# Attention over a graph: the running sum of eight messages, on TensorE or on the vector engine

## The chip, the cores and the metric

The kernel runs on one core of one Trainium2 chip. The metric is the device time of one launch in microseconds (us), the median of several runs. A core has five engines with instruction queues of their own: TensorE (PE in the profile; PEld is its loading of weights), VectorE (DVE), ScalarE (ACT), GpSimd (POOL) and SyncE (SP). They work side by side and meet at semaphores. SBUF is the core's memory, 128 partitions wide; TensorE writes its sums into PSUM.

## The reference, cut to what matters

Four layers of a graph network alternate with four feed-forward layers. The change touches the first graph layer alone, an attention over incoming edges:

```python
q = (nfeat @ Wq.T).reshape(n, 8, 32) / SCALING
k = (nfeat @ Wk.T).reshape(n, 8, 32)
v = (nfeat @ Wv.T).reshape(n, 8, 32)
attn = einsum('ehd,ehd->eh', k[src], q[dst]) + attn_bias
m = segment_max(attn, dst, n)
a = exp(attn - m[dst])
s = segment_sum(a, dst, n)
out = segment_sum(v[src] * (a / s[dst])[:, :, None], dst, n)
return out.reshape(n, 256) @ Wo.T
```

There are 3125 nodes and 103125 edges, sorted by their target node. All values are fp32.

## The kernel before

The program is a row of phases (`build_program`), with a barrier of all engines between two of them. `front_phase` makes q, k and v and sorts the nodes; `attention_phase` computes `out` without the division; `overflow_phase` takes the edges that a node has beyond its 64 slots; the phase `wo` divides and multiplies by `Wo`; the other layers follow.

In `attention_phase` a tile is 128 nodes, one per partition. A tile's edges are worked through in bodies of `R = 8` edges per node. The loop over bodies is unrolled by `SETS = 4`, so that each of the four bodies of a turn has its own buffers; here there are 116 bodies, 29 turns. What one body `b` (buffer `k = b % 4`, half `v = b % 2`) does, engine by engine:

- POOL issues eight gathers (L1998), each of 128 rows of k and v, 2 KB a row, into `got[k]`. It waits until ACT has written the indices (`index_ready`) and DVE has read the values of the body that had the buffer before (`released[k]`).
- DVE multiplies the gathered keys by q (L2110), sums over the 32 numbers of each head (L2113; the edge's bias is the 33rd), takes the maximum over the eight edges and the old maximum (L2118, into the tail of `out[k]`, the `peak`), and subtracts it (L2120). Then it waits for ACT's exponentials, which lie in PSUM, and multiplies the gathered values by them into `msg[k]` (L2123). A message row has `MSG` = 8 x 33 = 264 numbers, the 33rd of each head being the weight itself.
- ACT takes the exponentials (L2026), the old maximum for the next body (L2029), the factor `keep[k]` by which the old sum shrinks (L2030) and the weights as the 33rd numbers of `msg[k]` (L2031, which raises `keep_ready`), and then prepares later bodies (L2013, L2015, L2008).
- PE adds the eight rows of `msg[k]` in PSUM, by eight matmuls with the identity `ident` (L2045), and raises `summed`.
- DVE's `merge` runs `LAG = 2` bodies late: in body `b` it waits for `summed` of body `b - 2`, multiplies the sum before by `keep` (L2095) and adds PE's sum from PSUM (L2098), into that body's `out`. After the loop two merges are left over.
- SP stores `out[k]` (L1969) when `out_ready` says that it is merged. A `drain` on DVE waits until what it has issued is written; the merge has one between its two instructions and one at its end.

Before the loop, DVE's `plan` works out how many bodies there are and which tile each belongs to, while POOL gathers the rows of q (L1983).

Of the kernel before, what the change touches and what calls it, by code (L numbers as in the profile page):

```python
# [15 lines left out]
ALU = mybir.AluOpType  # L16
ACT = mybir.ActivationFunctionType
AX = mybir.AxisListType

P = 128  # L20
# [1444 lines left out]

R = 8
SETS = 4
LAG = 2
SLOTS = 64
MAIN = SLOTS // R  # L1470

# [12 lines left out]
HEADS = 8  # L1484
HD = F // HEADS
MSG = HEADS * (HD + 1)
# [413 lines left out]
def attention_phase(nc, name, a, perm, main_bodies, edges, kv_dram, q_dram, state_dram):  # L1900
# [3 lines left out]
    with ExitStack() as ctx:  # L1904
# [4 lines left out]
        index = [s.sb(f"index{k}", [P, R], i32) for k in range(SETS)]  # L1909
        prod = [s.sb(f"prod{v}", [P, R, HEADS, HD + 1]) for v in range(2)]  # L1910

        msg = [s.sb(f"msg{k}", [P, R, HEADS, HD + 1]) for k in range(SETS)]

        score = [s.sb(f"score{v}", [P, R + 1, HEADS]) for v in range(2)]
        keep = [s.sb(f"keep{k}", [P, HEADS]) for k in range(SETS)]
        out = [s.sb(f"out{k}", [P, STATE]) for k in range(SETS)]
        peak = [out[k][:, MSG:STATE] for k in range(SETS)]
        ident = s.sb("ident", [P, P])
        number = s.sb("number", [P, ALL_BODIES])
        ones = s.sb("ones", [P, TILES])  # L1920
        ends = s.sb("ends", [P, TILES])
# [5 lines left out]
        tile_of = s.sb("tile_of", [P, ALL_BODIES], i32)  # L1927
        piece_of = s.sb("piece_of", [P, ALL_BODIES], i32)
        groups = s.sb("groups", [P, 1], i32)
        p_msg = [s.ps(f"p_msg{k}", [P, 512]) for k in range(SETS)]  # L1930
        p_both = [s.ps(f"p_both{v}", [P, 512]) for v in range(2)]
        p_q = [p_both[v][:, 0:F] for v in range(2)]
        p_weight = [p_both[v][:, F:F + R * HEADS] for v in range(2)]
        const_loaded = s.sem("const_loaded")
        number_set = s.sem("number_set")
        plan_ready = s.sem("plan_ready")
        q_loaded = s.sem("q_loaded")
# [5 lines left out]
        shifted = s.sem("shifted")  # L1943
        weights_ready = s.sem("weights_ready")
        keep_ready = s.sem("keep_ready")
        summed = s.sem("summed")
        out_ready = s.sem("out_ready")
        stored = s.sem("stored")
        all_stored = s.sem("all_stored")
# [3 lines left out]
        def group_count(eng):  # L1953
            return eng.value_load(groups[0:1, 0:1], min_val=1, max_val=TILES * MAIN // SETS)

        with nc.Block() as block:

            @block.sync
            def _(sp):
                sp.dma_start(ident[:], a["ident"]).then_inc(const_loaded, 16)  # L1960
                sp.wait_ge(plan_ready, 1)
                with sp.Fori(0, group_count(sp)) as g:
                    for k in range(SETS):
                        b = g * SETS + k
                        t = sp.value_load(tile_of[0:1, bass.ds(b, 1)], min_val=0, max_val=TILES)
                        sp.wait_ge(out_ready, b + (LAG + 1))

                        sp.wait_ge(stored, 16 * b + 16 * SETS)
                        sp.dma_start(state_dram[bass.ds(t * P, P), :], out[k][:]).then_inc(stored, 16)  # L1969
                sp.wait_ge(stored, group_count(sp) * (16 * SETS) + 16 * SETS)  # L1970
                sp.sem_inc(all_stored, 1)

            @block.gpsimd
            def _(pool):
                pool.iota(number[:], [[1, ALL_BODIES]], base=0, channel_multiplier=0, allow_small_or_imprecise_dtypes=True)
                pool.drain().then_inc(number_set, 1)
                for k in range(SETS):
                    pool.sem_inc(released[k], 1)
                pool.sem_inc(stored, 16 * SETS)
                pool.sem_inc(summed, LAG)  # L1980
                pool.sem_inc(keep_ready, 1)
                for k in range(TILES):
                    pool.indirect_dma_start(out=q[:, k, :], out_offset=None, in_=q_dram,  # L1983
                                            in_offset=rows_at(perm[:, k, NODE:NODE + 1])).then_inc(q_loaded, 16)

                def wait_apart(sem, value):


                    pool.wait_ge(sem, value)
                    pool.sem_inc(pool_waited, 1)  # L1990

                wait_apart(plan_ready, 1)
                with pool.Fori(0, group_count(pool)) as g:
                    for k in range(SETS):
                        wait_apart(index_ready, g * SETS + (k + 1))
                        wait_apart(released[k], g + 1)
                        for r in range(R):
                            pool.indirect_dma_start(out=got[k][:, r, :], out_offset=None, in_=kv_dram,  # L1998
                                                    in_offset=rows_at(index[k][:, r:r + 1])).then_inc(gathered[k], 16)

            @block.scalar
            def _(act):
                def piece(b):
                    return act.value_load(piece_of[0:1, bass.ds(b, 1)], min_val=0, max_val=TILES * MAIN - 1)

                def find_index(b, k):
                    at = piece(b)
                    act.activation(index[k][:], source[:, bass.ds(at * R, R), 0], ACT.Copy).then_inc(index_ready, 1)  # L2008

                def stage(b, v):  # L2010

                    at = piece(b)
                    act.activation(p_q[v].rearrange("p (a n) -> p a n", a=1), q[:, bass.ds(at // MAIN, 1), :],  # L2013
                                   ACT.Copy, scale=SCALE)
                    act.activation(prod[v][:, :, :, HD], bias[:, bass.ds(at * R, R), 1:EDGE], ACT.Copy).then_inc(staged, 1)  # L2015

                act.wait_ge(plan_ready, 1)
                for k in range(SETS):
                    find_index(k, k)
                act.wait_ge(q_loaded, 16 * TILES)  # L2020
                stage(0, 0)
                with act.Fori(0, group_count(act)) as g:
                    for k in range(SETS):
                        b, v = g * SETS + k, k % 2
                        act.wait_ge(shifted, b + 1)
                        act.activation(p_weight[v], score[v][:, 0:R, :].rearrange("p r h -> p (r h)"),  # L2026
                                       ACT.Exp).then_inc(weights_ready, 1)

                        act.activation(score[1 - v][:, R, :], peak[k], ACT.Identity, bias=first[:, bass.ds(b + 1, 1)])  # L2029
                        act.activation(keep[k][:], score[v][:, R, :], ACT.Exp)  # L2030
                        act.activation(msg[k][:, :, :, HD], score[v][:, 0:R, :], ACT.Exp).then_inc(keep_ready, 1)  # L2031
                        stage(b + 1, 1 - v)
                        find_index(b + SETS, k)

            @block.tensor
            def _(pe):
                pe.wait_ge(const_loaded, 16)
                pe.wait_ge(plan_ready, 1)
                with pe.Fori(0, group_count(pe)) as g:
                    for k in range(SETS):  # L2040
                        b = g * SETS + k
                        pe.wait_ge(released[k], g + 2)
                        pe.wait_ge(keep_ready, b + 2)
                        for r in range(R):
                            last = nc.tensor.matmul(p_msg[k][:, 0:MSG], ident[:],  # L2045
                                                    msg[k][:, r].rearrange("p h d -> p (h d)"),
                                                    start=(r == 0), stop=(r == R - 1))
                        last.then_inc(summed, 1)

            @block.vector  # L2050
            def _(dve):
# [3 lines left out]
                def plan():  # L2055
                    every = [P, ALL_BODIES, TILES]
                    dve.memset(ones[:], 1.0)
                    dve.memset(score[0][:, R, :], -BIG)
                    for k in range(SETS):
                        dve.memset(out[k][:], 0.0)  # L2060
                        dve.memset(keep[k][:], 0.0)
                    for k in range(SETS - LAG, SETS):
                        dve.memset(p_msg[k][:, 0:MSG], 0.0)
                    dve.drain()
                    dve.tensor_tensor_scan(ends[:], ones[:], main_bodies[:], 0.0, ALU.mult, ALU.add)
                    dve.drain()
# [21 lines left out]
                def by_head(ap):  # L2088
                    return ap[:, 0:MSG].rearrange("p (h d) -> p h d", h=HEADS)

                def merge(k, count):

                    of = out[k % SETS]
                    dve.wait_ge(summed, count)
                    dve.tensor_tensor(by_head(of), by_head(out[(k - 1) % SETS]),  # L2095
                                      over(keep[k % SETS][:], [P, HEADS, HD + 1], "p (h a) -> p h a", a=1), ALU.mult)
                    dve.drain()
                    dve.tensor_tensor(of[:, 0:MSG], of[:, 0:MSG], p_msg[k % SETS][:, 0:MSG], ALU.add)  # L2098
                    dve.drain().then_inc(out_ready, 1)

                plan()
                with dve.Fori(0, group_count(dve)) as g:
                    for k in range(SETS):
# [16 lines left out]
                        dve.tensor_tensor(score[v][:], score[v][:], over(peak[k], [P, R + 1, HEADS], "p (a h) -> p a h", a=1),  # L2120
                                          ALU.subtract).then_inc(shifted, 1)
                        dve.wait_ge(weights_ready, b + 1)
                        dve.tensor_tensor(msg[k][:, :, :, 0:HD], values,  # L2123
                                          over(p_weight[v], wide, "p (r h a) -> p r h a", h=HEADS, a=1),
                                          ALU.mult).then_inc(released[k], 1)
                        merge(k - LAG, b + 1)
                total = group_count(dve) * SETS
                for late in range(LAG):
                    merge(late - LAG, total + (late + 1))


def overflow_phase(nc, name, perm, counts, edges_dram, kv_dram, q_dram, state_dram):
# [818 lines left out]
```

## Time and profile before

| what | us |
|---|---|
| median of 3 runs | 4272.67 (4272.11 to 4276.84) |
| the profiled execution | 4277.55 |
| its span, first to last instruction | 4276.1 |
| busy in it: PE, DVE, POOL, ACT | 3056.7, 2474.0, 1429.9, 1122.8 |
| the attention phase, from the first gather to the last merge | about 225 to 1407 |

An engine's busy time counts the instructions that compute or issue gathers, not waits or register work. A group of instructions is named by its line; "idle before" is the time in which the engine stood still just ahead of the group's instructions, and the arrow names what ended the wait. "issue" means that nothing which the profile shows was waited for.

### The profile page before, as it was taken

The page shows a single profiled execution, that of the slowest core. Times are in us where ns is not written, and L with a number is a line of the kernel's source. Part 1 is how long each engine was busy: PE and PEld are TensorE (multiplying, and loading weights), DVE is VectorE, ACT ScalarE, POOL GpSimd, SP SyncE. Part 2 cuts the span into 40 slices and gives each one's busy share as a digit, 9 for nine tenths or more (in the row PEclk, how much of TensorE's full clock was granted, in tenths as well). Part 3 has the DMA queues.
Part 4 walks back from the last instruction along what each step waited for, and adds up shares of the span by engine and source line. Part 5 has one row for each costly group of instructions (what it writes and reads, how often), then busy time and mean ns, then how long its engine had stood idle before and what let it go on. Part 6 is the DMA issues. An engine that isn't in the chain of part 4 may idle for free. (4 is left out here: it accounts for less than half of the span.)

```text
span 4276.1 us, 51012 instructions
## 1 busy us (share of the span) xinstructions
PE 3056.7 (71%) x15205; PEld 2509.5 (59%) x15205; DVE 2474.0 (58%) x4282; ACT 1122.8 (26%) x2246; POOL 1429.9 (33%) x1393
## 2 busy tenths in 40 slices
PE   4345655565665548658898589999749985699598
PEld 2234444443444336548888467777648874588486
DVE  8468888888888354369999641111336655133343
ACT  1111111111111122215555333333225541000121
POOL 4677777777777254336000000000000000001233
PEclk8667777778777769979999779999879997899799
DMA  3477777777777533335344420000174443645333
GB/s 96 144 204 222 224 224 222 224 224 223 224 223 221 182 128 64 61 96 220 149 175 184 167 91 13 12 12 6 50 143 144 128 127 104 242 165 174 109 65 53
DMA packets 289833, 613.00 MB, mean 143 GB/s; under 512 B 52204, under 2 KB 195696, under 8 KB 279760
## 3 DMA queue, kind: packets, MB, share of 16 engines
q0 software_dynamic: 105584, 294.01, 25.3%
q1 hardware_dynamic: 166800, 267.12, 18.3%
q10 hardware_dynamic: 17360, 50.80, 4.0%
q8 instruction: 43, 0.70, 0.1%
q14 instruction: 46, 0.38, 0.0%
HBM read 437.46 MB, written 176.95 MB: 144 GB/s over the span
## 5 line engine op out<-in xcount | busy, mean ns | idle before, releaser
L2045 PE MATMUL gnn_p_msg<-gnn_msg,gnn_ident 128*128 128x264 f32 x1856 | 683.5, 546 | 565.4 <-DVE gnn_msg L2123 565.4
L1998 POOL DMA_INDIRECT gnn_got<-kv,gnn_index x928 | 879.5, 948 | 282.9 <-issue 282.9
L2045 PEld LDWEIGHTS gnn_p_msg<-gnn_msg,gnn_ident 128*128 128x128 f32 x1856 | 508.4, 281 | 740.5 <-issue 613.0
L2502 PE MATMUL tables_p_pair<-tables_spread,tables_hot 128*128 128x100 f32 x3328 | 395.5, 278 | 18.7 <-DVE tables_spread L2476 18.7
L2502 PEld LDWEIGHTS tables_p_pair<-tables_spread,tables_hot 128*128 128x128 f32 x3328 | 380.8, 193 | 32.8 <-DVE tables_spread L2476 32.8
L2110 DVE TENSOR_TENSOR gnn_prod<-gnn_got,gnn_p_both 128x2048 f32<-128x2048 f32 x116 | 265.3, 2287 | 159.1 <-DMA gnn_got<-kv,gnn_index 159.1
L737 DVE SCALAR_TENSOR_TENSOR ffn_acc<-ffn_pC,ffn_gates,ffn_acc 128x256 f32<-128x256 f32 x200 | 88.9, 480 | 395.2 <-PE ffn_pC L588 395.2
L2783 PE MATMUL gnn_p_sum<-gnn_hs,gnn_edge 128*128 x2500 | 287.4, 278 | 35.0 <-DVE gnn_edge L2813 34.5
L2783 PEld LDWEIGHTS gnn_p_sum<-gnn_hs,gnn_edge 128*128 128x128 f32 x2500 | 284.3, 194 | 39.4 <-issue 39.1
L1141 PE MATMUL ffn_pA<-ffn_hw,ffn_slabs 128*128 128x256 f32 x1250 | 274.9, 382 | 33.0 <-DMA ffn_beta<-in_L_ffn_beta 33.0
L508 ACT ACTIVATE ffn_h<-ffn_pA,ffn_hb,ffn_hs 128x384 f32<-128x384 f32 (+1 forms) x320 | 197.8, 618 | 352.1 <-PE ffn_pA L558 352.1
L2123 DVE TENSOR_TENSOR gnn_msg<-gnn_got,gnn_p_both 128x2048 f32<-128x2048 f32 x116 | 265.3, 2287 | 34.1 <-ACT gnn_p_both L2026 34.1
L2113 DVE TENSOR_REDUCE gnn_score<-gnn_prod 128x64 f32<-128x2112 f32 x116 | 272.9, 2353 | 8.6
L1141 PEld LDWEIGHTS ffn_pA<-ffn_hw,ffn_slabs 128*128 128x128 f32 x1250 | 238.1, 191 | 65.7 <-DMA ffn_beta<-in_L_ffn_beta 33.4
L2813 DVE SCALAR_TENSOR_TENSOR gnn_edge<-gnn_steep,gnn_cell 128x1152 f32<-128x1152 f32 (+1 forms) x150 | 190.5, 1270 | 130.1 <-PE gnn_p_sum L2783 78.9
L2026 ACT ACTIVATE gnn_p_both<-gnn_score 128x64 f32<-128x64 f32 x116 | 26.4, 228 | 900.7 <-DVE gnn_score L2120 900.7
L2474 DVE TENSOR_TENSOR tables_hot<-tables_low_c,tables_iota 128x1024 f32<-128x1024 f32 x208 | 253.3, 1218 | 0.0
L1030 POOL DMA_INDIRECT by_expert<-ffn_xn,ffn_place_i x100 | 98.2, 982 | 363.3 <-DVEq L1312 332.5
L2759 ACT ACTIVATE gnn_steep<-gnn_number,gnn_minus 128x1152 f32<-128x1152 f32 (+1 forms) x150 | 177.4, 1184 | 149.2 <-DVEq L2815 113.8
L148 POOL MEMSET h_epsb<- 128x1 f32 x1 | 0.1, 99 | 633.6 <-POOLq L51 633.6
L588 PE MATMUL ffn_pC<-ffn_wc,ffn_h 128*128 128x256 f32 x800 | 190.1, 395 | 3.9 <-DVE ffn_acc L726 3.9
L558 PE MATMUL ffn_pA<-ffn_all_xT,ffn_wa 128*128 x640 | 181.8, 438 | 0.0
(414 smaller groups left out, 4662.4 us busy)
## 6 DMA issues: line engine op xcount, KB each, us to landing
weight_table<-tables_weight_slab SPq DMA_DIRECT2D x13, 3200.0 KB
count_table<-tables_count_row SPq DMA_DIRECT2D x13, 3200.0 KB
ffn_slabs<-weight_table SPq DMA_DIRECT2D x25, 1600.0 KB, 6.8
gnn_cell<-count_table ACTq DMA_DIRECT2D x50, 576.0 KB, 3.8
state<-gnn_out SPq DMA_DIRECT2D x116, 136.0 KB
ffn_xs<-by_expert SPq DMA_DIRECT2D x60, 260.0 KB, 3.3
gnn_got<-kv,gnn_index POOLq DMA_INDIRECT x928, 3.7
ffn_x<-x SPq DMA_DIRECT2D x20, 640.0 KB, 5.3
```

The lines of the kernel that those rows point to most:

```text
L508: act.activation(to[:, m, t0 * P:t1 * P], pA[:, j % 4, 0:(t1 - t0) * P], hidden_act[layer][0], bias=hb[layer][:, e, m:m + 1], scale=scale) ...
L588: last = nc.tensor.matmul(pC[:, t * F:(t + 1) * F], last_h[:, k, t * P:(t + 1) * P], wc[:, e, k, :], start=(k == 0), stop=(k == KC - 1))
L1141: last = nc.tensor.matmul(pA[j % 2][:, 0:F], slabs[:, j % SLABS, b * P:(b + 1) * P], hw[:, b, :], start=(b == 0), stop=(b == TILES - 1))
L1998: pool.indirect_dma_start(out=got[k][:, r, :], out_offset=None, in_=kv_dram, in_offset=rows_at(index[k][:, r:r + 1])).then_inc(gathered[k] ...
L2045: last = nc.tensor.matmul(p_msg[k][:, 0:MSG], ident[:], msg[k][:, r].rearrange("p h d -> p (h d)"), start=(r == 0), stop=(r == R - 1))
L2110: dve.tensor_tensor(prod[v][:, :, :, 0:HD], keys, over(p_q[v], wide, "p (a h d) -> p a h d", a=1, h=HEADS), ALU.mult)
L2113: dve.tensor_reduce(score[v][:, 0:R, :].rearrange("p r h -> p (r h)"), prod[v][:].rearrange("p r h d -> p (r h) d"), AX.X, ALU.add)
L2123: dve.tensor_tensor(msg[k][:, :, :, 0:HD], values, over(p_weight[v], wide, "p (r h a) -> p r h a", h=HEADS, a=1), ALU.mult).then_inc(relea ...
L2474: dve.tensor_tensor(hot[c % AHEAD][:], across_tiles(low_c[:, at], CHUNK, P), counting(CHUNK, P), ALU.is_equal)
L2502: last = nc.tensor.matmul(at, hot[c % AHEAD][:, r, :], spread[c % AHEAD][:, r, :], start=True, stop=True)
L2783: last = nc.tensor.matmul(p_sum[:, to:to + C], of[:, b * P:(b + 1) * P], rhs.rearrange("p a d -> p (a d)"), start=False, stop=False)
L2813: dve.scalar_tensor_tensor(edge[v][:, 0:w], steep[v][:, 0:w], 1.0, cell[k][:, 0:w], ALU.min, ALU.mult).then_inc(edge_ready, 1)
```

## The change

PE has no part in the running sum any more. DVE adds the eight rows of a body's `msg` itself: it adds the second half to the first (4 rows of 264 numbers, 1056 at once), then again (2 rows, 528), then again (1 row, 264), each time in place, and adds what is left to the kept sum in `out[k]`. It does that in the body itself and not two bodies later, so `LAG`, the semaphore `summed` and the two late merges go; DVE waits for `keep_ready` of its own body ahead of the multiply by `keep`. `msg` shrinks from four buffers to two, `ident` and the PSUM tiles `p_msg` go, as does most of the clearing in `plan`. SP waits for the body whose `out` it stores.

```diff
-LAG = 2
...
-        msg = [s.sb(f"msg{k}", [P, R, HEADS, HD + 1]) for k in range(SETS)]
+        msg = [s.sb(f"msg{v}", [P, R, HEADS, HD + 1]) for v in range(2)]
...
-        ident = s.sb("ident", [P, P])
...
-        p_msg = [s.ps(f"p_msg{k}", [P, 512]) for k in range(SETS)]
...
             def _(sp):
-                sp.dma_start(ident[:], a["ident"]).then_inc(const_loaded, 16)
...
-                        sp.wait_ge(out_ready, b + (LAG + 1))
+                        sp.wait_ge(out_ready, b + 1)
...
-                pool.sem_inc(summed, LAG)
...
-                        act.activation(msg[k][:, :, :, HD], score[v][:, 0:R, :], ACT.Exp).then_inc(keep_ready, 1)
+                        act.activation(msg[v][:, :, :, HD], score[v][:, 0:R, :], ACT.Exp).then_inc(keep_ready, 1)
...
-            @block.tensor
-            def _(pe):
-                pe.wait_ge(const_loaded, 16)
-                pe.wait_ge(plan_ready, 1)
-                with pe.Fori(0, group_count(pe)) as g:
-                    for k in range(SETS):
-                        b = g * SETS + k
-                        pe.wait_ge(released[k], g + 2)
-                        pe.wait_ge(keep_ready, b + 2)
-                        for r in range(R):
-                            last = nc.tensor.matmul(p_msg[k][:, 0:MSG], ident[:],
-                                                    msg[k][:, r].rearrange("p h d -> p (h d)"),
-                                                    start=(r == 0), stop=(r == R - 1))
-                        last.then_inc(summed, 1)
...
-                    for k in range(SETS):
-                        dve.memset(out[k][:], 0.0)
-                        dve.memset(keep[k][:], 0.0)
-                    for k in range(SETS - LAG, SETS):
-                        dve.memset(p_msg[k][:, 0:MSG], 0.0)
+                    dve.memset(out[SETS - 1][:, 0:MSG], 0.0)
...
-                def merge(k, count):
-
-                    of = out[k % SETS]
-                    dve.wait_ge(summed, count)
-                    dve.tensor_tensor(by_head(of), by_head(out[(k - 1) % SETS]),
-                                      over(keep[k % SETS][:], [P, HEADS, HD + 1], "p (h a) -> p h a", a=1), ALU.mult)
-                    dve.drain()
-                    dve.tensor_tensor(of[:, 0:MSG], of[:, 0:MSG], p_msg[k % SETS][:, 0:MSG], ALU.add)
-                    dve.drain().then_inc(out_ready, 1)
+                def halve(rows, k, n):
+
+                    flat = rows[:].rearrange("p r h d -> p (r h d)")
+                    to = flat[:, 0:n * MSG] if n > 1 else out[k][:, 0:MSG]
+                    dve.drain()
+                    if n > 1:
+                        dve.tensor_tensor(to, flat[:, 0:n * MSG], flat[:, n * MSG:2 * n * MSG], ALU.add)
+                        return
+                    dve.tensor_tensor(flat[:, 0:MSG], flat[:, 0:MSG], flat[:, MSG:2 * MSG], ALU.add)
+                    dve.drain()
+                    dve.tensor_tensor(to, to, flat[:, 0:MSG], ALU.add)
...
-                        dve.tensor_tensor(msg[k][:, :, :, 0:HD], values,
+                        dve.tensor_tensor(msg[v][:, :, :, 0:HD], values,
                                           over(p_weight[v], wide, "p (r h a) -> p r h a", h=HEADS, a=1),
                                           ALU.mult).then_inc(released[k], 1)
-                        merge(k - LAG, b + 1)
-                total = group_count(dve) * SETS
-                for late in range(LAG):
-                    merge(late - LAG, total + (late + 1))
+                        dve.wait_ge(keep_ready, b + 2)
+                        dve.tensor_tensor(by_head(out[k]), by_head(out[(k - 1) % SETS]),
+                                          over(keep[k][:], [P, HEADS, HD + 1], "p (h a) -> p h a", a=1), ALU.mult)
+                        for n in (R // 2, R // 4, R // 8):
+                            halve(msg[v], k, n)
+                        dve.drain().then_inc(out_ready, 1)
```

## Rows read from the trace of the kernel before

**Rows 1.** Busy time by stretch: us, each engine, granted clock, DMA share, GB/s.
```profile
core 0: us, PE busy (x) PEld busy (x) DVE busy (x) ACT busy (x) POOL busy (x), PEclk, DMA share, GB/s
225.00:1407.00 1182.00, 683.45 (x1856) 508.37 (x1856) 954.45 (x816) 222.45 (x843) 879.47 (x928) 0.75 0.75 220
1407.00:1425.00 18.00, 0.00 (x0) 0.00 (x0) 2.17 (x4) 0.00 (x0) 10.17 (x12) 0.60 0.73 248
1425.00:1435.00 10.00, 7.23 (x23) 5.61 (x24) 2.96 (x6) 1.24 (x1) 7.87 (x8) 0.50 0.49 154
```
**Rows 2.** Groups by line, 225 to 1407 us: count, busy us, mean ns, idle before.
```profile
L1998 POOL DMA_INDIRECT gnn_got<-kv,gnn_index x928 | 879.5, 948 | 282.9 <-issue 282.9
...
L2045 PE MATMUL gnn_p_msg<-gnn_msg,gnn_ident 128*128 128x264 f32 x1856 | 683.5, 546 | 565.4 <-DVE gnn_msg L2123 565.4
...
L2110 DVE TENSOR_TENSOR gnn_prod<-gnn_got,gnn_p_both 128x2048 f32<-128x2048 f32 x116 | 265.3, 2287 | 159.1 <-DMA gnn_got<-kv,gnn_index 159.1
L2098 DVE TENSOR_TENSOR gnn_out<-gnn_out,gnn_p_msg 128x264 f32<-128x264 f32 x118 | 50.7, 429 | 8.8
L2095 DVE TENSOR_TENSOR gnn_out<-gnn_out,gnn_keep 128x264 f32<-128x264 f32 x118 | 50.3, 426 | 4.3 <-PE gnn_p_msg L2045 3.3 <-issue 1.0
```
**Rows 3.** One line alone, L1998 and L2110: ns min/median/max, first and last start.
```profile
L1998 POOL DMA_INDIRECT gnn_got<-kv,gnn_index x928: 942/949/963, 225.1 to 1386.2; - x186
...
L2110 DVE TENSOR_TENSOR gnn_prod<-gnn_got,gnn_p_both x116: 2286/2287/2290, 237.6 to 1391.3; 128x2048 f32<-128x2048 f32 x116
```
**Rows 4.** Timeline 636 to 649 us: start, us, instruction, idle before it.
```profile
636.89 0.43 DVE L2098 TENSOR_TENSOR gnn_out<-gnn_out,gnn_p_msg 128x264 f32<-128x264 f32 x1
...
638.56 2.29 DVE L2110 TENSOR_TENSOR gnn_prod<-gnn_got,gnn_p_both 128x2048 f32<-128x2048 f32 x1 [1.23 <-DMA gnn_got<-kv,gnn_index]
...
643.44 0.28 DVE L2118 TENSOR_REDUCE gnn_out<-gnn_score 128x8 f32<-128x72 f32 x1 [0.17 <-issue]
...
644.33 2.29 DVE L2123 TENSOR_TENSOR gnn_msg<-gnn_got,gnn_p_both 128x2048 f32<-128x2048 f32 x1 [0.29 <-ACT gnn_p_both L2026]
...
644.52 0.30 ACT L2031 ACTIVATE gnn_msg<-gnn_score 128x64 f32<-128x64 f32 x1
...
646.53 0.43 DVE L2095 TENSOR_TENSOR gnn_out<-gnn_out,gnn_keep 128x264 f32<-128x264 f32 x1
...
647.03 0.43 DVE L2098 TENSOR_TENSOR gnn_out<-gnn_out,gnn_p_msg 128x264 f32<-128x264 f32 x1
```
**Rows 5.** The loop's own line (DVEq is DVE's sequencer), 636 to 640 us.
```profile
L2102 DVEq ALU_OP  x1: 40/40/40, 637.4 to 637.4; - x1
...
L2102 DVEq FUSED_REGOPS  x1: 63/63/63, 637.8 to 637.8; - x1
```
**Rows 6.** Two lines of the front phase that read two SBUF tensors.
```profile
L1517 DVE TENSOR_TENSOR front_edge_pen<-front_edge_slot,front_edge_degree x5: 491/491/493, 134.3 to 172.4; 128x320 f32<-128x320 f32 x5
...
L1524 DVE TENSOR_TENSOR edges<-edges,front_edge_pen x5: 2824/2825/2826, 143.9 to 177.7; 128x2560 f32<-128x2560 f32 x5
```
**Rows 7.** Timeline of the front phase, 149 to 159 us: additions and a gather.
```profile
155.21 2.83 DVE L1524 TENSOR_TENSOR edges<-edges,front_edge_pen 128x2560 f32<-128x2560 f32 x1 [7.51 <-DMA edges<-in_edges,perm]
155.36 3.49 POOL L1508 DMA_INDIRECT edges<-in_edges,perm  x1 [0.30 <-issue]
...
158.11 0.49 DVE L1517 TENSOR_TENSOR front_edge_pen<-front_edge_slot,front_edge_degree 128x320 f32<-128x320 f32 x1
```
**Rows 8.** Timeline of the table phase, 1943 to 1950 us: products and a gather.
```profile
1943.31 1.22 DVE L2474 TENSOR_TENSOR tables_hot<-tables_low_c,tables_iota 128x1024 f32<-128x1024 f32 x1
1943.38 1.97 POOL L2438 DMA_INDIRECT right<-xt,tables_right_at  x1 [0.30 <-issue]
...
1944.60 0.57 DVE L2476 TENSOR_TENSOR tables_spread<-tables_spread,tables_w_c 128x400 f32<-128x400 f32 x1
```
**Rows 9.** Timeline of the first gather, the first product and the last merge.
```profile
225.05 0.94 POOL L1998 DMA_INDIRECT gnn_got<-kv,gnn_index  x1 [0.30 <-issue]
...
237.60 2.29 DVE L2110 TENSOR_TENSOR gnn_prod<-gnn_got,gnn_p_both 128x2048 f32<-128x2048 f32 x1 [28.84 <-DMA gnn_got<-kv,gnn_index]
...
1405.47 0.43 DVE L2095 TENSOR_TENSOR gnn_out<-gnn_out,gnn_keep 128x264 f32<-128x264 f32 x1 [3.34 <-PE gnn_p_msg L2045]
1405.98 0.43 DVE L2098 TENSOR_TENSOR gnn_out<-gnn_out,gnn_p_msg 128x264 f32<-128x264 f32 x1
```

More of the change, by code:

```diff
@@ L1933, in attention_phase @@
         p_weight = [p_both[v][:, F:F + R * HEADS] for v in range(2)]
-        const_loaded = s.sem("const_loaded")
         number_set = s.sem("number_set")
@@ L1945, in attention_phase @@
         keep_ready = s.sem("keep_ready")
-        summed = s.sem("summed")
         out_ready = s.sem("out_ready")
```

## The prediction

> **What bounds the kernel now.** I read the views from coarse to fine. The stretches first: the attention phase runs from about 225 to 1407 us, 1182 us of a span of 4276.1, and every phase ends at a barrier, so what this phase loses or gains arrives at the end in full [rows 1]. TensorE is busy for 683 us of it and VectorE (DVE) for 954 [rows 1], yet neither sets the pace. The groups by line show who does: DVE idles 159.1 us ahead of the first product of a body, and the releaser is the gather's DMA [rows 2]. GpSimd (POOL) issues 928 gathers, eight for each of 116 bodies, 0.948 us each with 282.9 us of "issue" between them, that is 0.305 us each [rows 2]; it never waits for anybody. The view of one line gives the pace: (1386.2 - 225.1) / 927 = 1.2525 us per gather, 10.02 us per body; the first products start (1391.3 - 237.6) / 115 = 10.03 us apart [rows 3]. So POOL's issuing is the bound, and DVE follows it.
>
> How much room has DVE? Of its 159.1 us idle, 28.84 are the start of the phase [rows 9], so (159.1 - 28.84) / 115 = 1.13 us per body. TensorE's sums, which the change removes, lie beside both: DVE waits for them once, 3.3 us, at the very end [rows 2, 9].
>
> **The change, part by part.**
>
> TensorE's eight matmuls per body go (1856 of 546 ns in all [rows 2]). They are not on the path, so removing them saves only the 3.3 us wait at the end and the two late merges behind the loop, which the end computed below contains. Their absence costs nothing afterwards either: TensorE already stands idle between the phases and starts the next one at half its clock (granted 0.60 with no matmul, then 0.50 [rows 1]), the lower of its two levels, 1.2 GHz; it will do the same after a longer idle time.
>
> DVE's merge was: multiply the kept sum (L2095, 426 ns), add the PSUM sum (L2098, 429 ns) [rows 2]. Now it is the same multiply, then additions of 1056, 528 and 264 elements and one more of 264 into the kept sum, all fp32 with both inputs in SBUF, each behind a drain. The durations come from the trace's own additions of this kind: 320 elements take 491 ns, 2560 take 2825 [rows 6]; the slope is 2334 / 2240 = 1.042 ns an element over a fixed 158 ns. That gives 1.258 + 0.708 + 0.433 + 0.433 us. The 264-element rows say 0.426 and 0.429 instead of 0.433 [rows 2]; I take 0.43 for the two, in all 2.83 us. The bounds are narrow: 2 per cent either way, 7 us over the phase.
>
> The gaps. Behind a drain the next DVE instruction starts 0.07 us after the end of the one before: L2095 646.53 + 0.426 to L2098 at 647.03 [rows 2, 4]. There are four such gaps now, one before.
>
> Between bodies DVE's wait for the gather hid the loop's own work; that cover goes. With a drain and two waits that are long satisfied, DVE needs 0.17 us (L2118 [rows 4]); I take that for three of four bodies. At the fourth the loop turns: the kept sum is done at 636.89 + 0.43 = 637.32, the counter at 637.4, the registers of the next turn at 637.8 + 0.06 [rows 4, 5]. I add 0.09 for the waits and the start and get 0.63 us. The mean is (3 x 0.17 + 0.63) / 4 = 0.285 us. The ends: 0.07 everywhere (a bare drain) or 0.63 everywhere.
>
> The new wait for keep_ready ahead of the multiply waits for nobody: ScalarE's last exponential of the body starts at 644.52 and takes 0.30 us, while the product ahead of the multiply ends at 646.6 [rows 4]. If that cover failed, the whole DVE queue behind it would stand, and after it the released gather buffers; 1.8 us is a wide margin. SyncE's store now waits for its own body's sum, with three bodies until its buffer is needed again, more than 30 us. Ten memsets of the plan go and one comes; the first gather is started by POOL's own queue, with the usual 0.30 us in front [rows 9], so I take nothing for it, at most 2 us of gain.
>
> The DVE chain of one body: from the first product to the multiply 646.53 - 638.56 = 7.97 us [rows 4]; multiply 0.426; four gaps 0.29; additions 2.83; edge 0.285. Sum 11.80 us, against POOL's 10.02. **The bound moves to DVE.** The first product starts at 237.60 as now [rows 9], so the last addition ends at 237.60 + 116 x 11.80 - 0.29 = 1606.1. Now the last one ends at 1405.98 + 0.43 = 1406.4 [rows 9]. Difference: +199.7 us.
>
> One thing could spoil this sum, the gathers themselves. A gather that starts while DVE adds from two SBUF inputs is held: started at 155.36 under an addition that ended at 158.04, it took 3.49 us instead of 0.95 and ended 0.81 after the addition [rows 7]. The table stage shows the same in series: 1.97 us under a DVE product of 1.22 us [rows 8]. All five instructions of the new merge have two SBUF inputs. A gather is let in as soon as a gap opens, needs some 0.82 us from there, 0.30 us pass, and the next one asks 0.13 us after its start (0.95 - 0.82), so 1.25 us later. Held for the whole 1056-element addition (1.26 us at worst), it is let in at that one's end; 1.25 us later the next falls on the end of the third addition (0.07 + 0.71 + 0.07 + 0.43 = 1.28) and is held for 0.03. So POOL loses at most about 1.3 us per body and needs 11.3 us, still under DVE's 11.80. The gathers run up to four bodies ahead; DVE does not wait for them.
>
> The other direction: does DVE wait for a gather in progress? In the same rows no: the held gather is let in at 158.04 and works until 158.85, while DVE's next two-input addition starts at 158.11, 0.07 after the one before, and the same at 1944.60 [rows 7, 8]. The Trainium skill ("SBUF — State Buffer", the section on the two sides of the memory) says more: it describes the port pair that VectorE shares with GpSimd as an exclusive lock, "the loser fully blocks", held for the whole instruction by whichever came first. The held gathers agree with that; the DVE starts at 158.11 and 1944.60 do not. What it would do here is the third rival below.
>
> **The rivals.**
> 1. POOL stays the bound, at a worse pace: every two-input instruction holds a gather for its whole length. 10.02 + 0.43 + 2.83 = 13.28 us a body, 1.48 over the DVE chain, +172 us on my forecast: 4644. For it: the held gathers. Against it: the spacing worked out above; and DVE's gaps let a gather in each time.
> 2. Not slower. The flat halves lie side by side, and the additions could run at several elements per cycle of the vector engine. It decides at a total of 1.13 us of room less the 0.285 us edge, plus the 0.43 us old addition, less three gaps (0.22): the four additions would have to take 1.06 us instead of 2.83. POOL would then stay the bound and only the tail of the two late merges would go, some 5 us: 4268. Against it: the flat fp32 addition of 2560 elements took 2.825 us [rows 6].
> 3. DVE waits for each running gather: a gather slips into each of the four gaps and holds the next instruction 0.82 us: 3.3 us a body, +381 us, 4853. Against it rows 7 and 8.
>
> **How the numbers follow.** The sum is made against the profiled execution, 4277.55 us with a span of 4276.1: 4277.55 + 199.7 = 4477. That execution lies 4.9 us (0.11 per cent) over the median of the runs, 4272.67, so put on the median I forecast 4272.67 + 199 = 4471, rounded down. The chance of this case is 0.90; of rival 1 0.04, of rival 2 0.03, of rival 3 0.03. The edge's ends are 116 x (0.07 - 0.285) = -25 us and 116 x (0.63 - 0.285) = +40; these make the range, 4446 to 4512, and the 2 per cent of the additions lies inside it. The three rivals, 1 in 10, stay outside. Faster or slower by over 0.2 per cent (8.5 us, about what a measurement of this kernel can tell from no change): slower 0.97 (the main case and rivals 1 and 3), same 0.02 and faster 0.01 (rival 2, split).
>
> **What would show each step.** In the profile after: first products 11.8 us apart, with no DMA as releaser after the first; POOL waiting now, for released buffers; additions of 1.26, 0.71, 0.43 and 0.43 us; some gathers of 1 to 2.2 us instead of 0.95; the gap at each fourth body near 0.6 us and 0.17 at the others; the next phase starting near 1611 us. I am wrong if DVE still waits for gathers (rival 1), if an addition starts long after its drain (rival 3), if the additions take under half of what I give them (rival 2), or if a later phase changes its length.

## The result and the profile after

The changed kernel is slower: 4481.53 us median of 8 runs (4474.89 to 4488.69) against 4272.65 of 8 (4270.98 to 4276.84), a ratio of 1.0488 with a 95% interval of [1.0476, 1.0499]. The forecast was 4471, in a range of 4446 to 4512. The profiled execution of the changed kernel took 4480.77 us, its span is 4479.2.

In the changed file the gather is L1991, the first product L2086, the product into `msg` L2099, the multiply by `keep` L2103, the halvings L2071 and L2073, the addition into the kept sum L2075. The stretches, for [rows 1] (us, each engine, granted clock, DMA share, GB/s):

```profile
core 0: us, PE busy (x) PEld busy (x) DVE busy (x) ACT busy (x) POOL busy (x), PEclk, DMA share, GB/s
225.00:1616.00 1391.00, 0.00 (x0) 0.00 (x0) 1231.86 (x1161) 222.59 (x843) 963.46 (x929) 0.50 0.65 187
1616.00:1634.00 18.00, 3.32 (x12) 2.84 (x13) 2.09 (x3) 1.24 (x1) 13.56 (x14) 0.50 0.85 294
```

The groups by line in 225 to 1625 us, different shapes kept apart for DVE, for [rows 2] (count, busy us, mean ns, idle before and who ended it):

```profile
L1991 POOL DMA_INDIRECT gnn_got<-kv,gnn_index x928 | 963.9, 1039 | 383.4 <-issue 263.6 <-DVE gnn_msg L2099 119.8
...
L2086 DVE TENSOR_TENSOR gnn_prod<-gnn_got,gnn_p_both 128x2048 f32<-128x2048 f32 x116 | 265.4, 2288 | 66.7 <-issue 36.6 <-DMA gnn_got<-kv,gnn_index 30.1
L2099 DVE TENSOR_TENSOR gnn_msg<-gnn_got,gnn_p_both 128x2048 f32<-128x2048 f32 x116 | 265.3, 2287 | 34.1 <-ACT gnn_p_both L2019 34.1
L2071 DVE TENSOR_TENSOR gnn_msg<-gnn_msg 128x1056 f32<-128x1056 f32 x116 | 146.0, 1259 | 8.6
L2071 DVE TENSOR_TENSOR gnn_msg<-gnn_msg 128x528 f32<-128x528 f32 x116 | 82.1, 708 | 8.8
L2073 DVE TENSOR_TENSOR gnn_msg<-gnn_msg 128x264 f32<-128x264 f32 x116 | 50.3, 434 | 8.6
L2075 DVE TENSOR_TENSOR gnn_out<-gnn_out,gnn_msg 128x264 f32<-128x264 f32 x116 | 50.3, 433 | 8.7
```

Read the idle columns. Before, DVE waited 159.1 us for gathers and POOL for nobody [rows 2]. Now DVE waits for a gather once, the 30.1 us of the phase's start, and POOL waits 119.8 us for DVE's L2099, which releases a gather buffer. The bound has changed sides. The first products of the changed kernel, for [rows 3]:

```profile
L2086 DVE TENSOR_TENSOR gnn_prod<-gnn_got,gnn_p_both x116: 2286/2289/2290, 237.0 to 1599.5; 128x2048 f32<-128x2048 f32 x116
```

They start (1599.5 - 237.0) / 115 = 11.85 us apart, where it was 10.03. One body in the timeline (1000 to 1026 us; start, us, instruction, idle before it), for [rows 4]:

```profile
1003.50 0.43 DVE L2103 TENSOR_TENSOR gnn_out<-gnn_out,gnn_keep 128x264 f32<-128x264 f32 x1
1004.00 2.04 DVE L2071 TENSOR_TENSOR gnn_msg<-gnn_msg 128x1056 f32<-128x1056 f32 x2
1004.37 1.71 POOL L1991 DMA_INDIRECT gnn_got<-kv,gnn_index  x1 [1.72 <-DVE gnn_msg L2099]
1006.12 0.43 DVE L2073 TENSOR_TENSOR gnn_msg<-gnn_msg 128x264 f32<-128x264 f32 x1
1006.39 0.99 POOL L1991 DMA_INDIRECT gnn_got<-kv,gnn_index  x1 [0.30 <-issue]
1006.63 0.43 DVE L2075 TENSOR_TENSOR gnn_out<-gnn_out,gnn_msg 128x264 f32<-128x264 f32 x1
1007.26 2.29 DVE L2086 TENSOR_TENSOR gnn_prod<-gnn_got,gnn_p_both 128x2048 f32<-128x2048 f32 x1 [0.20 <-issue]
```

The two halvings of L2071 stand as one entry of 2.04 us. The gather that starts under the first of them, at 1004.37, is held: 1.71 us instead of 0.95, its end at 1006.08 lies 0.82 behind that halving's, 1004.00 + 1.26 = 1005.26. DVE's next instructions start on time all the same, each 0.07 to 0.08 us behind the one before. At the end of the phase:

```profile
1610.60 0.43 DVE L2075 TENSOR_TENSOR gnn_out<-gnn_out,gnn_msg 128x264 f32<-128x264 f32 x1
1615.76 0.34 SPq L123 DMA_DIRECT2D wo_ident<-in_ident  x1
```

The last addition ends at 1611.03, where the last merge ended at 1406.41 [rows 9]: 204.6 us later. From there to the end of the span it is 4479.2 - 1611.0 = 2868.2 us now and 4276.1 - 1406.4 = 2869.7 before. All of the loss is in this phase.

### The profile page after: what moved, and what is told of

Read it like the earlier page. It is cut to its first block and busy times, and to the rows that moved or that the text cites. A ratio compares the mean times of both kernels' runs of the same rounds, so it can differ in the third digit from the quotient of the medians.

```text
span 4479.2 us, 47880 instructions
## 1 busy us (share of the span) xinstructions
PE 2376.8 (53%) x13349; PEld 2003.5 (45%) x13349; DVE 2749.9 (61%) x4617; ACT 1121.8 (25%) x2246; POOL 1515.0 (34%) x1393
## 5 line engine op out<-in xcount | busy, mean ns | idle before, releaser
L1991 POOL DMA_INDIRECT gnn_got<-kv,gnn_index x928 | 963.9, 1039 | 383.4 <-issue 263.6
L2086 DVE TENSOR_TENSOR gnn_prod<-gnn_got,gnn_p_both 128x2048 f32<-128x2048 f32 x116 | 265.4, 2288 | 66.7 <-issue 36.6
L2099 DVE TENSOR_TENSOR gnn_msg<-gnn_got,gnn_p_both 128x2048 f32<-128x2048 f32 x116 | 265.3, 2287 | 34.1 <-ACT gnn_p_both L2019 34.1
L2089 DVE TENSOR_REDUCE gnn_score<-gnn_prod 128x64 f32<-128x2112 f32 x116 | 272.9, 2353 | 8.6
L1141 PEld LDWEIGHTS ffn_pA<-ffn_hw,ffn_slabs 128*128 128x128 f32 x1250 | 238.2, 191 | 65.5 <-DMA ffn_beta<-in_L_ffn_beta 33.3
L2071 DVE TENSOR_TENSOR gnn_msg<-gnn_msg 128x1056 f32<-128x1056 f32 x232 | 228.1, 983 | 17.4
```

Source lines behind the costliest of these rows:

```text
L1141: last = nc.tensor.matmul(pA[j % 2][:, 0:F], slabs[:, j % SLABS, b * P:(b + 1) * P], hw[:, b, :], start=(b == 0), stop=(b == TILES - 1))
L2071: dve.tensor_tensor(to, flat[:, 0:n * MSG], flat[:, n * MSG:2 * n * MSG], ALU.add)
L2086: dve.tensor_tensor(prod[v][:, :, :, 0:HD], keys, over(p_q[v], wide, "p (a h d) -> p a h d", a=1, h=HEADS), ALU.mult)
L2089: dve.tensor_reduce(score[v][:, 0:R, :].rearrange("p r h -> p (r h)"), prod[v][:].rearrange("p r h d -> p (r h) d"), AX.X, ALU.add)
L2099: dve.tensor_tensor(msg[v][:, :, :, 0:HD], values, over(p_weight[v], wide, "p (r h a) -> p r h a", h=HEADS, a=1), ALU.mult).then_inc(relea ...
```

## The experiments

The theory: DVE's own chain of instructions, 11.85 us a body, sets the pace; POOL's work and TensorE's absence are no part of it. The rivals: that the held gathers are paid for in time, and that TensorE's idleness costs something.

**TensorE put back beside the changed kernel.**

```diff
+            @block.tensor
+            def _(pe):
...
+                with pe.Fori(0, group_count(pe)) as g:
+                    for k in range(SETS):
+                        b = g * SETS + k
+                        pe.wait_ge(keep_ready, b + 2)
+                        for r in range(R):
+                            nc.tensor.matmul(p_msg[k][:, 0:F], ident[:], q[:, r, :], start=(r == 0), stop=(r == R - 1))
```

> The changed kernel with TensorE put back to work beside it: eight matmuls of 128x256 a body, on rows of q, into PSUM that nobody reads. Theory (VectorE's own chain of 11.85 us a body sets the pace, and that TensorE is idle costs nothing): no difference, 4474 to 4489 us, first products 11.85 us apart. Rival (TensorE's absence is part of the loss, by a lower clock afterwards or otherwise): faster than 4470.

Measured: 4480.14 us, ratio to before 1.0486 [1.0468, 1.0503]; the first products are again 11.85 us apart. With TensorE busy for 684.67 us of the phase the time is what it is with TensorE idle, so its absence is no part of the loss:

```profile
239.00:1616.00 1377.00, 684.67 (x1856) 523.04 (x1856) 1231.78 (x1160) 220.85 (x840) 956.08 (x918) 0.72 0.65 187
```

**One gather a body, in the changed kernel.**

```diff
-                        for r in range(R):
+                        for r in range(1):
                             pool.indirect_dma_start(out=got[k][:, r, :], out_offset=None, in_=kv_dram,
...
-                        dve.wait_ge(gathered[k], g * (16 * R) + 16 * R)
+                        dve.wait_ge(gathered[k], g * 16 + 16)
```

> The changed kernel with one gather a body instead of eight; the other seven rows of each buffer are gathered once ahead of the loop, so the sums are over stale rows. POOL then has about 1.3 us of work a body. Theory (VectorE's chain alone): first products stay 11.80 to 11.90 us apart. Rival (running gathers hold VectorE back, or POOL still sets the pace through the held gathers): under 11.6 us.

The first products of this kernel, by their line:

```profile
L2093 DVE TENSOR_TENSOR gnn_prod<-gnn_got,gnn_p_both x116: 2287/2287/2290, 265.9 to 1628.4; 128x2048 f32<-128x2048 f32 x116
```

(1628.4 - 265.9) / 115 = 11.85 us: not a hundredth less with an eighth of the gathers. POOL has time to spare in this kernel, as its gathers by line show:

```profile
L1997 POOL DMA_INDIRECT gnn_got<-kv,gnn_index x116 | 190.0, 1638 | 1139.7 <-DVE gnn_msg L2106 1103.8 <-issue 35.9
```

It waits 1103.8 us for DVE, so neither the bandwidth of the gathers nor POOL's pace takes anything from DVE here. The one gather a body that is left is still held (1.638 us in the mean), so this run does not settle what a gather in progress does to DVE; the starts in the trace after do, as told under the gathers below. (The total, 4513.13 us in one run, contains 28 more gathers ahead of the loop.)

**One gather a body, in the kernel before.** The same edit there.

> The kernel before with one gather a body instead of eight; the other seven rows of each buffer are gathered once ahead of the loop, so the sums are over stale rows. It shows VectorE's chain of before by itself. Theory: 8.90 + 0.32 = 9.22 us between first products. Rival (TensorE's late sums or the stores are close behind the gathers): over 9.6 us.

```profile
L2117 DVE TENSOR_TENSOR gnn_prod<-gnn_got,gnn_p_both x116: 2286/2289/2290, 264.7 to 1326.3; 128x2048 f32<-128x2048 f32 x116
```

(1326.3 - 264.7) / 115 = 9.23 us, the chain of before by itself, and 4206.32 us in one run, faster than before although it too has the 28 gathers in front; that is the theory's 9.22, and the rival's 9.6 is out. So the bounds stand measured: DVE before 9.23, the pace that POOL set 10.03, DVE after 11.85. The change adds 2.62 us to DVE's chain; 0.80 of it would have been free.

**One halving alone, on the kernel before.**

```diff
-                        for r in range(R):
+                        for r in range(R // 2):
...
+                        dve.drain()
+                        dve.wait_ge(keep_ready, b + 2)
+                        flat = msg[k][:].rearrange("p r h d -> p (r h d)")
+                        dve.tensor_tensor(flat[:, 0:R // 2 * MSG], flat[:, 0:R // 2 * MSG], flat[:, R // 2 * MSG:R * MSG],
+                                          ALU.add).then_inc(halved, 1)
                         merge(k - LAG, b + 1)
```

> The kernel before, with one halving alone: VectorE adds rows 4 to 7 to rows 0 to 3 (1056 elements), TensorE sums the four that are left, and the merge stays two bodies late. Theory (the longer of two chains sets the pace): VectorE's chain of before, 8.90 + 0.32 of edge, and 0.07 + 1.26 on top: 10.55 us a body against POOL's 10.02, so +0.52 x 116 = 60 us: 4333. Rival (a held gather costs its hold): POOL 10.02 + up to 1.26 = 11.28 us, up to +145: 4417.

Measured: 4348.75 us against 4274.06, ratio 1.0179 [1.0162, 1.0196]; +75 where the theory said +60 and the rival +145. The first products by their line, and then three of the groups by line:

```profile
L2111 DVE TENSOR_TENSOR gnn_prod<-gnn_got,gnn_p_both x116: 2286/2289/2289, 239.1 to 1463.6; 128x2048 f32<-128x2048 f32 x116
```

```profile
L1999 POOL DMA_INDIRECT gnn_got<-kv,gnn_index x928 | 950.7, 1025 | 282.6 <-issue 282.6
...
L2111 DVE TENSOR_TENSOR gnn_prod<-gnn_got,gnn_p_both 128x2048 f32<-128x2048 f32 x116 | 265.4, 2288 | 65.9 <-issue 36.2 <-DMA gnn_got<-kv,gnn_index 29.7
L2130 DVE TENSOR_TENSOR gnn_msg<-gnn_msg 128x1056 f32<-128x1056 f32 x116 | 145.9, 1258 | 19.0 <-issue 19.0
```

The period is (1463.6 - 239.1) / 115 = 10.65 us, 0.10 over the expected 10.55. The 0.10 is in the last row: 19.0 us idle ahead of the halving, 0.16 each and not 0.07. A wait on a counter of the loop stands between the drain and the halving, as two waits do ahead of L2118 with its 0.17 us [rows 4]; that the wait makes the difference is likely, but was not tried by itself. The gathers come close: with their holds POOL needs (950.7 + 282.6) / 116 = 10.63 us a body here. The two bounds lie so near each other that the time alone can't part theory and rival; the idle columns say that DVE is the bound by a hair, as it waits for a gather only at the start (29.7 us).

**One row alone, on the kernel before.** The same edit with row 7 added to row 0 (264 elements) and seven matmuls.

> The kernel before, with one addition of 264 elements on VectorE (row 7 to row 0) and seven matmuls instead of eight. Theory (VectorE has 1.13 us of room less the 0.32 us of edge, 0.81 us a body): the 0.07 + 0.43 us fit into it, chain 9.72 us against 10.02 of POOL; no difference to before, 4264 to 4281. Rival (the second two-input instruction holds a gather of POOL, which is the bound here, so the hold is paid for): up to 0.43 us a body, up to 4322.

Measured: 4281.58 us against 4274.76, ratio 1.0021 [1.0012, 1.0030]. That is just over the theory's 4264 to 4281. The added row and the gap ahead of it are 0.60 us of DVE's time per body (50.2 + 19.1 = 69.3 us in the phase); they all but vanish in DVE's room, as the theory has it, but not to nothing: the rival holds for a small part.

```profile
L1999 POOL DMA_INDIRECT gnn_got<-kv,gnn_index x928: 942/946/1204, 225.1 to 1392.2; - x186
...
L2111 DVE TENSOR_TENSOR gnn_prod<-gnn_got,gnn_p_both x116: 2286/2287/2290, 237.8 to 1397.0; 128x2048 f32<-128x2048 f32 x116
```

Some gathers now take up to 1.204 us, where before none took over 0.963 [rows 3]; in all they are busy for 885.6 us where it was 879.5 [rows 2]. The first products span 1159.2 us instead of 1153.7, and these 5.5 us are most of the 6.8 that the medians differ by. Where POOL is the bound, as here, a hold is paid for.

**One reduction in place of the three halvings, in the changed kernel.**

```diff
-                        for n in (R // 2, R // 4, R // 8):
-                            halve(msg[v], k, n)
+                        dve.drain()
+                        dve.tensor_reduce(eight[v][:], msg[v][:].rearrange("p r h d -> p (h d) r"), AX.X, ALU.add)
+                        dve.drain()
+                        dve.tensor_tensor(out[k][:, 0:MSG], out[k][:, 0:MSG], eight[v][:], ALU.add)
```

> The changed kernel with the three halvings replaced by one reduction over the eight rows (128x264 from 128x2112) and the addition into the kept sum. Theory (VectorE's chain alone): 2.353 (the other reduction of 2112 elements) + 0.07 + 0.433 = 2.86 us in place of 2.833 + 3 x 0.074 = 3.06, so 0.20 us less a body, 11.65 us, and 116 x 0.20 = 23 us less: 4459. Rival (the 0.73 us a body by which gathers are held is paid for in time): the reduction has one input, the holds of the long additions go, and up to 0.73 us more a body is saved: down to 4375.

Measured: 4642.10 us, ratio 1.0866 [1.0848, 1.0885]; both expectations missed, with the wrong sign. The reduction itself is dear. The groups, this reduction and the kernel's other one of as many elements, and then the first products by their line:

```profile
L2095 DVE TENSOR_REDUCE gnn_eight<-gnn_msg 128x264 f32<-128x2112 f32 x116 | 456.2, 3933 | 8.5
L2078 DVE TENSOR_REDUCE gnn_score<-gnn_prod 128x64 f32<-128x2112 f32 x116 | 272.9, 2353 | 8.5
```

```profile
L2075 DVE TENSOR_TENSOR gnn_prod<-gnn_got,gnn_p_both x116: 2286/2287/2290, 238.2 to 1759.4; 128x2048 f32<-128x2048 f32 x116
```

The theory's chain was right and its price for the reduction wrong. With the measured one, the multiply, the addition, two gaps and the edge, DVE's chain is 7.97 + 3.93 + 0.43 + 0.43 + 0.15 + 0.32 = 13.23 us, and the first products are (1759.4 - 238.2) / 115 = 13.23 us apart. The gathers are held less (0.967 us in the mean for 1.039), and nothing is left over that this could have gained.

**The kept sum as a ninth row, reduced with the others.**

```diff
-                        dve.tensor_tensor(by_head(out[k]), by_head(out[(k - 1) % SETS]),
+                        dve.tensor_tensor(msg[v][:, R], by_head(out[(k - 1) % SETS]),
                                           over(keep[k][:], [P, HEADS, HD + 1], "p (h a) -> p h a", a=1), ALU.mult)
...
+                        dve.drain()
+                        dve.tensor_reduce(out[k][:, 0:MSG], msg[v][:].rearrange("p r h d -> p (h d) r"), AX.X, ALU.add)
```

> The changed kernel with the kept sum times keep written as a ninth row of the messages, and one reduction over the nine rows straight into the new kept sum: no addition at all. Theory (VectorE's chain alone): multiply 0.43 and reduction of 2376 elements, 2.353 + 264 / 0.96 ns = 2.63, with one gap; against multiply, reduction, addition with two gaps that is 0.433 + 0.074 - 0.275 = 0.23 us less a body than with the reduction over eight rows: 11.42 us, 4481 - 116 x 0.43 = 4432. Rival (what holds gathers is paid for): more than that, under 4400.

Measured: 4629.94 us, ratio 1.0831 [1.0814, 1.0847]; the same miss. The reduction took 4.37 us instead of 2.63. Here the gathers are back at 945 ns in the mean, the holds all but gone; the first products are 13.13 us apart, and DVE's chain with the reduction as measured gives 13.12.

**The numbers of one sum laid side by side.** The step from one number of a sum to the next is 1056 bytes in the two kernels above; here it is 4, and the product L2088 writes with a step of 32.

```diff
-        msg = [s.sb(f"msg{v}", [P, R, HEADS, HD + 1]) for v in range(2)]
+        msg = [s.sb(f"msg{v}", [P, HEADS, HD + 1, R]) for v in range(2)]
...
-                        dve.tensor_tensor(msg[v][:, :, :, 0:HD], values,
+                        dve.tensor_tensor(msg[v][:, :, 0:HD, 0:R].rearrange("p h d r -> p r h d"), values,
...
+                        dve.tensor_reduce(eight[v][:], msg[v][:].rearrange("p h d r -> p (h d) r"), AX.X, ALU.add)
```

> The kernel with one reduction over the eight rows again, but with the messages laid out so that the eight numbers of one sum lie side by side; the product that writes them steps 32 bytes from one number to the next instead of 4. Theory (the 3.93 us of the reduction before came from its step of 1056 bytes between the numbers of one sum): the reduction takes 2.35 us, the product stays at 2.29, first products 11.65 us apart, 4459. Rival (the price only moves to the strided write): the product takes 3.9 us or so, period over 12.5 us. Rival (a reduction to 264 outputs is dearer whatever the layout): the reduction stays near 3.9.

Measured: 4620.01 us, ratio 1.0821 [1.0803, 1.0839]; the first rival. The reduction takes the theory's 2.35 us, but the price has moved to the write, and the first products are 13.10 us apart:

```profile
L2088 DVE TENSOR_TENSOR gnn_msg<-gnn_got,gnn_p_both 128x2048 f32<-128x2048 f32 x116 | 443.9, 3826 | 34.1 <-ACT gnn_p_both L2020 34.1
L2095 DVE TENSOR_REDUCE gnn_eight<-gnn_msg 128x264 f32<-128x2112 f32 x116 | 272.9, 2353 | 8.5
```

**The same layout with the ninth number.** The two edits together.

> The same layout with the kept sum as a ninth number of each sum, reduced straight into the new kept sum. Theory: reduction of 2376 elements 2.63 us, multiply 0.43 and product 2.29 unchanged, 11.42 us a body, 4432. Rival (strided writes cost): product and multiply longer, period over 12 us.

Measured: 4613.07 us, ratio 1.0806 [1.0788, 1.0824]. Again the rival, with first products 13.02 us apart: the reduction takes the 2.63 us expected, but the product 3.80, and the multiply, which now writes with a step of 36 bytes, 0.623 instead of 0.426:

```profile
L2087 DVE TENSOR_TENSOR gnn_msg<-gnn_got,gnn_p_both 128x2048 f32<-128x2048 f32 x116 | 440.3, 3795 | 34.1 <-ACT gnn_p_both L2019 34.1
L2094 DVE TENSOR_REDUCE gnn_out<-gnn_msg 128x264 f32<-128x2376 f32 x116 | 304.8, 2628 | 8.5
...
L2091 DVE TENSOR_TENSOR gnn_msg<-gnn_out,gnn_keep 128x264 f32<-128x264 f32 x116 | 72.2, 623 | 0.0
```

No version that gathers all its rows beats the kernel before.

## Why the prediction was right, and where it was off

**The bound.** It was POOL, and it is DVE. The view after shows the change of sides (the idle columns above), and the two kernels with one gather a body measure DVE's chains apart from POOL: 9.23 before, where the prediction's own terms give 8.90 + 0.285 = 9.19, and 11.85 after.

**The sum.** Additions 1.259 + 0.708 + 0.434 + 0.433 = 2.83 us, as forecast; the gaps behind drains 0.075 each, 0.30 for 0.29; from the first product to the multiply 7.97. The term that was mis-sized is the edge between bodies: 36.6 us over 115, 0.318 each, for a forecast of 0.285. In the bodies that do not turn the loop it is 0.20 us (the 0.17 that was borrowed had one drain and two waits as well; why it is 0.03 more is open), and at the turn 0.69 for 0.63; a timeline row of such a turn:

```profile
1042.93 2.29 DVE L2086 TENSOR_TENSOR gnn_prod<-gnn_got,gnn_p_both 128x2048 f32<-128x2048 f32 x1 [0.69 <-issue]
```

A body is 11.85 instead of 11.80 us; over the phase the edge makes 3.8 us of that, the gaps 1.1 and the additions 0.4. The first product starts 0.6 us earlier, within the 2 us of gain that the prediction allowed for a shorter plan. The phase lost 204.6 us for a forecast of 199.7.

**The base.** The median lies 10.5 us over the forecast, and 4.9 of them are the phase. The rest comes from what the sum was put on: the profiled executions are 4480.77 - 4277.55 = 203.2 us apart, the medians 208.9, as the profiled execution of before lay 4.9 us over its median and that of after 0.8 under. Rounding down twice makes 1.4 us more, and the shorter rest of the program takes 1.5 back. Why one execution is 5 us longer than another is open.

**The gathers.** The forecast that some are held and that nobody pays is what happened: they take 84 us more in all (963.9 for 879.5), 0.73 us a body under the bound of 1.3, the longest one 1.95 us, and POOL has 119.8 us to spare. The kernel with one gather a body shows that DVE doesn't pay; the kernel with one row shows the other case, where POOL is the bound and the hold counts. The spacing worked out for them holds too: the gather after the held one, at 1006.39, starts under the third addition, is let in at its end, 1006.12 + 0.43 = 1006.55, and ends 0.82 us later, so it takes 0.99 us. That DVE waits for a gather in progress (the third rival) is ruled out by the starts: of the 116 additions into the kept sum (L2075), 104 begin under a running gather, and they begin 0.07 to 0.08 us behind the addition before, as the other 12 do. The Trainium skill ("SBUF — State Buffer", "Who interferes with whom") has a VectorE instruction with two SBUF inputs contend with a GpSimd instruction that reads SBUF. The held gathers, 1.71 for 0.95 us, agree. The Trainium skill has the later of the two block in full there, and for an addition that comes second the trace does not agree: the one at 1006.63 starts under the gather of 1006.39 and runs its 0.43 us. In which part of its time a gather reads SBUF, no run here shows.

**TensorE.** Idle for 1.4 ms, it starts the next phase at a granted clock of 0.50, the lower level of 1.2 GHz, as it did before [rows 1], and the rest of the program is 1.5 us shorter, not longer. With its work put back, the granted clock is 0.50 there as well (1634 to 1644 us), and the time is the same.

## What to carry to other kernels

Read first which engine waits for which: an engine at 81% of a phase (DVE, 954 of 1182 us) that waits once per body for the one that sets the pace has only that wait as room, here 0.80 us a body once its own gaps are counted, and what goes beyond it goes into the time whole. Taking work from an engine that nobody waits for gained nothing here, though TensorE was busy for 683 us of the phase. When a cover goes, count what it hid: drains, waits and the loop's turn were 0.07 to 0.7 us each, invisible as long as DVE waited for gathers anyway.

## What was not expected of the hardware

In these runs a step of 32 bytes or more between fp32 elements is dear on VectorE, reading or writing. The reduction with a step of 1056 bytes took 3.933 us for 2.353 with its numbers side by side, (3933 - 2353) / 2112 = 0.75 ns an element more; the product that writes with a step of 32 bytes 3.826 for 2.287, 0.75 ns an element; the multiply with a step of 36 bytes 0.623 for 0.426, again 0.75. One reduction instead of three halvings, fewer instructions, so cost 160 us. The trace of before held the price already: the maximum L2118 reads its 72 numbers with a step of 32 bytes. From the 2.353 us that 2112 numbers side by side take (L2078 above) and the prediction's 1.042 ns an element it would take an estimated 0.23 us without the step; it took 0.28 [rows 4], and 0.05 us over 72 numbers is about 0.7 ns each. The Trainium skill ("SBUF — State Buffer", "Door 1: The DMA port swizzle") says that SBUF is reached in lines of 16 bytes and that an access that crosses to a new line pays a penalty; the three steps, all over 16 bytes, agree with that, and at the step of 4 bytes the extra time is absent. That these lines are the cause is not shown, as no step between 4 and 32 bytes was measured.
